# Edge attributes of a graph attention kernel loaded for two groups of edges per transfer

**Profiler page.** One profiled execution on the slowest core, in us unless ns is written; L12 is line 12 of the kernel. 1 busy time (PEld: TensorE's weight loads), 2 busy tenths in 40 slices (PEclk: granted clock), 3 DMA queues, 4 the chain that ended last, 5 costly groups with the idle time before them and its releaser, 6 DMA issues. The chain is left out here.

```text
span 2599.6 us, 50519 instructions
## 1 busy us (share of the span) xinstructions
PE 2273.6 (87%) x12110; PEld 1836.5 (71%) x12110; DVE 2150.6 (83%) x6172; ACT 1932.8 (74%) x4100; POOL 1681.4 (65%) x1791
## 2 busy tenths in 40 slices
PE   6588898898998998989999899988998998989976
PEld 5354577777777777777777777777777777777765
DVE  5378688888888888888888888888888888888877
ACT  4466687777777777777777787777777777777856
POOL 1476466666666666666666666666666666667661
PEclk9799899999999999999999999999999999999998
DMA  9585688888888888888888888888888888888862
GB/s 295 124 192 172 213 260 245 257 258 253 257 258 258 256 253 253 260 256 255 257 262 263 256 258 259 257 250 255 259 256 251 263 255 255 260 255 261 257 222 99
DMA packets 319094, 636.12 MB, mean 245 GB/s; under 512 B 83484, under 2 KB 140944, under 8 KB 319064
## 3 DMA queue, kind: packets, MB, share of 16 engines
q0 software_dynamic: 129840, 418.60, 53.5%
q1 hardware_dynamic: 188232, 214.41, 27.9%
q10 hardware_dynamic: 992, 2.79, 0.3%
HBM read 576.86 MB, written 58.74 MB: 244 GB/s over the span
## 5 line engine op out<-in xcount | busy, mean ns | idle before, releaser
L946 POOL DMA_INDIRECT e_kv<-kv_tab,e_idx x1568 | 1506.3, 961 | 696.8 <-issue 450.3
L1146 DVE TENSOR_TENSOR e_gated<-e_kv,e_gate_ps 128x1024 f32<-128x1024 f32 x788 | 957.1, 1215 | 291.6 <-DMA e_kv<-kv_tab,e_idx 288.5
L1074 ACT ACTIVATE e_gate_ps<-e_gate_ps 128x1024 f32<-128x1024 f32 x786 | 793.4, 1009 | 398.8 <-PE e_gate_ps L1007 391.5
L1006 PE MATMUL e_gate_ps<-wd_hi_lo,high 128*128 128x512 f32 x1572 | 712.3, 453 | 206.3 <-DVE e_gated L1146 204.5
L994 PE MATMUL e_sum_ps<-e_gated,weighed_hot 128*128 128x256 f32 x3168 | 815.7, 380 | 15.2 <-issue 12.9
L994 PEld LDWEIGHTS e_sum_ps<-e_gated,weighed_hot 128*128 128x128 f32 x3168 | 572.1, 190 | 94.6 <-issue 13.7
L1007 PE MATMUL e_gate_ps<-wd_bias,low 128*128 128x512 f32 x1572 | 619.9, 394 | 0.0
L1156 DVE CUSTOM_DVE_ANT_0 e_gated<-e_gated,e_q_ps 128x256 f32<-128x256 f32 x1576 | 589.5, 408 | 2.0 <-PE e_q_ps L1026 1.8
L1090 ACT ACTIVATE weighed_hot<-hot,e_attn 128x128 f32<-128x128 bf16 x1580 | 516.5, 400 | 79.6 <-DVE e_attn L1166 79.2
L1006 PEld LDWEIGHTS e_gate_ps<-wd_hi_lo,high 128*128 128x128 f32 x1572 | 295.6, 188 | 334.0 <-issue 206.8
L1025 PE MATMUL e_q_ps<-q_win,hot_t 128*128 128x256 f32 x1572 | 404.4, 288 | 1.6
(11 more groups left out here) (157 smaller groups left out, 1470.3 us busy)
## 6 DMA issues: line engine op xcount, KB each, us to landing
e_attr<-attr_groups_dram SPq DMA_DIRECT2D x784, 128.0 KB, 4.7
e_kv<-kv_tab,e_idx POOLq DMA_INDIRECT x1568, 5.3
e_q_next<-q_tab SPq DMA_DIRECT2D x98, 256.0 KB, 5.0
sum_tab<-e_sums SPq DMA_DIRECT2D x100, 128.0 KB
e_prior<-sum_tab SPq DMA_DIRECT2D x99, 128.0 KB
kv_tab<-l_kv_out SPq DMA_DIRECT2D x49, 256.0 KB, 4.3
q_tab<-l_q_out SPq DMA_DIRECT2D x49, 256.0 KB, 4.2
sum_tab<-zeros SPq DMA_DIRECT2D x10, 640.0 KB, 6.1
```

Of the source, the lines that this page charges most:

```text
L946: pool.indirect_dma_start(kv[:, k, :], None, kv_tab, bass.IndirectOffsetOnAxis(ap=idx[:, k:k + 1], axis=0)).then_inc(kv_landed[k // G][k % ...
L1006: nc.tensor.matmul(gate_ps[:, k, :], high[:, s % 2, cols], wd_hi_lo[:], start=True, stop=False)
L1074: nc.scalar.activation(gate_ps[:, 2 * p:2 * p + 2, :], gate_ps[:, 2 * p:2 * p + 2, :], ACT.Silu).then_inc(silu_ready[s][p], 1)
L1146: nc.vector.tensor_tensor(gated[:, pair(s, p), :], kv[:, pair(s, p), :], gate_ps[:, 2 * p:2 * p + 2, :], ALU.mult).then_inc(gated_ready[s] ...
```

**Old kernel.**

| | us |
|---|---|
| median of 3 runs | 2596.06 |
| lowest and highest | 2591.96, 2602.01 |
| the profiled execution, its own time | 2601.65 |
| its span in the trace | 2599.6 |
| PE busy | 2273.6 (87%) |
| DVE busy | 2150.6 (83%) |
| ACT busy | 1932.8 (74%) |
| POOL busy | 1681.4 (65%) |
| DMA queue of the gathers, share of the 16 engines | 53.5% |
| DMA queue of the loads and stores, share | 27.9% |

**Reference program.**

```python
q = x_norm @ Wq.T + bq;  k = x_norm @ Wk.T + bk;  v = x_norm @ Wv.T + bv
dk = silu(edge_attr @ Wdk.T + bdk)
dv = silu(edge_attr @ Wdv.T + bdv)
attn = sum(q[dst] * k[src] * dk, axis=1)
attn = silu(attn) * cosine_cutoff(edge_weight)
msg = v[src] * dv * attn[:, None]
agg = segment_sum(msg, dst)
out = agg @ Wo.T + bo
```

**Patch.** The two groups of a pair (0 and 1, 2 and 3) are loaded by one call: two transfers of 256 KB in place of four of 128 KB. Both wait until `low` of both groups is made, and they raise one semaphore for the pair, for which ACT waits ahead of each of the two groups.

```diff
-        attr_landed, idx_landed, q_landed = sems("attr_landed", GROUPS), sems("idx_landed", 2), sem("q_landed")
+        attr_landed, idx_landed, q_landed = sems("attr_landed", GROUPS // 2), sems("idx_landed", 2), sem("q_landed")
...
                 def load_attr(c, t):
+
                     sp.wait_ge(go, 1)
                     sp.wait_ge(low_ready[c], visit.prev)
-                    part = attr_groups[bass.ds(t * (GROUPS * R) + c * R, R), :]
-                    sp.dma_start(attr[0:R, c, :], part).then_inc(attr_landed[c], 16)
-                    sp.dma_start(attr[R:P, c, :], part).then_inc(attr_landed[c], 16)
+                    sp.wait_ge(go, 1)
+                    sp.wait_ge(low_ready[c + 1], visit.prev)
+                    part = attr_groups[bass.ds(t * (GROUPS * R) + c * R, 2 * R), :].rearrange("(g r) n -> r g n", g=2)
+                    sp.dma_start(attr[0:R, c:c + 2, :], part).then_inc(attr_landed[c // 2], 16)
+                    sp.dma_start(attr[R:P, c:c + 2, :], part).then_inc(attr_landed[c // 2], 16)
...
                         load_attr(0, t)
-                        load_attr(1, t)
                         load_idx(0, t)
                         load_attr(2, t)
-                        load_attr(3, t)
...
                 def round_attr(c):
-                    act.wait_ge(attr_landed[c], visit.now32)
+                    act.wait_ge(attr_landed[c // 2], visit.now32)
```

**Predicted.** The prediction took POOL's sixteen gathers a visit to bound the edge stage: 15.4 us gathers, 4.6 us issue idle and 2.5 us landing waits make 22.5 us. Saving 0.04 us over 98 visits, 4 us, gave 2592 us, range 2568 to 2624 us.

**Effect.** The edit cost 6.7% of the run time.

With the change the kernel takes 2774.80 us (median of 8 runs, 2761.15 to 2783.45) against 2600.66 us before (8 runs): 1.0669 times as long, 95% interval 1.0643 to 1.0694. The profiled execution after took 2766.69 us, its span is 2764.5 us.

What follows compares the result with a forecast made beforehand.

Steps and rivals of the forecast that it cites:

- POOL's gathers and their landing set the pace: Edge stage: POOL's sixteen gathers a visit bound it; 15.4 us gathers, 4.6 us issue idle, 2.5 us landing waits.
- no engine waits for attributes: Attribute loads of groups 2 and 3 serve the visit after, so they are not on the path that sets the pace.
- SyncE's four saved issues: SyncE saves four issues of about 0.5 us a visit, worth nothing by themselves, as POOL's index-buffer release holds it.
- groups 0 and 1 would be out about 0.9 us sooner: Attribute loads of groups 0 and 1: two issues in place of four finish some 0.9 us sooner.
- groups 2 and 3 would start about 1.2 us later: Attribute loads of groups 2 and 3: the first half waits for group 3's low part, starting about 1.2 us later.
- their end and q_next would hardly move: The end of the groups 2 and 3 loads and the load of q_next stay near 1308 us.
- the landing waits see the same bytes: POOL's gather waits: one burst slightly earlier, one slightly later, net a few hundredths of a microsecond a visit in favour.
- The gain of 0.04 us a visit for fewer transfers: Attribute loads: fewer transfers to complete, estimated at 0.04 us times 98 visits, 4 us in favour.
- The strongest way to the other side: Denser bursts delay POOL's gathers: 0.15 us on each of two waits adds 29 us, to 2625 us; no own chance given.

**Why the prediction was wrong.**

A visit is one block of edges against one window of nodes, 98 in all. The main cause: POOL, which issues sixteen gathers a visit and sets the pace, waits twice a visit for gathers to land, and the changed attribute loads make the gathers that it waits for land later (over all gathers, 6.2 us at the median instead of 5.3). The first wait comes behind the loads of groups 0 and 1, the second behind those of groups 2 and 3. The two together grew from 2.84 to 4.43 us a visit, 1.59 us times 98 visits = 156 us, and the gather instructions, 969 instead of 961 ns, add 13 us, against 164.9 us between the two spans. Two parts of the change do this:

- The size of one transfer. With 256 KB for groups 0 and 1 only, and the burst's start where it was, the kernel took 2656.36 us, and nearly all of the growth was in the wait behind that burst (1.55 to 2.08 us). With issue spread over the same time and with the same rows, two transfers of 256 KB took 2699.64 us and four of 128 KB took 2615.31 us. With the whole change but each transfer cut to 128 KB, the first wait came back from 2.02 to 1.44 us. Size and number of transfers change together in all of these.
- The late start. Groups 2 and 3 now wait until the low part of group 3 is made, and leave 1.9 us instead of 0.6 us after the load of indices that POOL's release lets go. With the transfers of 128 KB kept and only these waits moved, the kernel took 2668.52 us, and only the wait behind that burst grew (1.29 to 2.06 us; 2.41 with the whole change). That run also moved the burst's end and the load of q_next by 1.1 us, which the change does not. With 64 KB transfers these two moved as far and the start did not, and that wait was 1.62 us; so the late start is the larger part of it, as far as two runs with different sizes can say.

Point by point:

- That POOL's gathers and their landing set the pace was right. The prediction added a visit up from sixteen gathers (15.4 us), idle time put down to issue (4.6 us) and waits for landing (2.5 us); after the change the same sum is 15.5 + 4.6 + 4.0 = 24.1 us, against 24.2 us for a visit. (The 2.84 and 4.43 us above also hold the idle time at these two places that the list of waits puts down to issue.) The other fourteen gathers of a visit stand 0.30 us behind the one before them in both kernels.
- That no engine waits for attributes was right: with the change, too, the list of waits has no line for them. That SyncE's four saved issues are worth nothing in themselves has no run of its own.
- That groups 0 and 1 would be out about 0.9 us sooner was right (1.1 us in the mean), and so was that groups 2 and 3 would start about 1.2 us later (1.3 us in the mean) while their end and q_next would hardly move (q_next goes 3.4 us after the load of the indices in both timelines).
- The step that failed is the one after it: that the landing waits see the same bytes, one burst slightly earlier and one slightly later, for a net of a few hundredths of a microsecond a visit in favour. The same bytes are not the same load on a gather that lands last. The wait behind the burst that went out sooner grew by 0.47 us, and the wait behind the later one by 1.12 us. The gain of 0.04 us a visit for fewer transfers had no row behind it, and no run shows it.
- The strongest way to the other side was named with the right place, denser bursts that delay the gathers POOL waits for, but at 0.15 us a wait, and the range ended where that price ended (2624 and 2625 us). Density is also not what did it in the first wait: spread over more time, the 256 KB transfers cost more (2699.64 against 2656.36 us). Neither the size of a transfer nor the late start had a price of its own.

A mechanism for the size is at hand but not shown, as no trace here has the order in which an engine serves its queues. In the Trainium skill, the page DMA: Bandwidth & Descriptors, section Queues, rings and completion order, says that each DMA engine takes turns between the queues that have work and drains a whole packet of descriptors before it switches. If one transfer's share on an engine is one packet, a transfer of 256 KB holds the turn twice as long against a gather; by that rule, the direction agrees with 2699.64 against 2615.31 us. Whether one share is one packet is not seen here. The same rule would have a further gain from 64 KB transfers, and there the kernel took 2655.20 us: gathers landed in 5.2 us, but the bursts lasted longer and the gather instructions took 985 ns instead of 961.

The same page, section Rules for kernel authors, advises to coalesce many small transfers into one large one, as those under 64 KB are mostly overhead. In this case the measurement decides against going on from 128 to 256 KB: 1.0226 times the time for one burst of two, and 1.0669 for the whole change.

What stays open: how much of the second wait's growth beyond 2.06 us (to 2.41) is size and how much is the quicker issue. The change cut to 128 KB had 2.36 us there, with four issues in 1.8 us in place of about 2.4, so size is not needed for most of it. No run leaves the start of groups 2 and 3 where it was and gives only them 256 KB, and none starts them late without moving something else. Nor is it shown why the gather instructions vary in length.

**What to carry to other kernels.**

When an engine waits for the landing of the last transfers of a batch, list what else is issued on the DMA engines in the microseconds ahead of that wait: the size and the place of those transfers can set the wait, although nobody waits for them and their bytes are the same. Fewer issues on a queue that has time to spare brought no gain here, and a merged transfer starts only when the last of its buffers is free; here 1.3 us of delay and doubled size cost 6.7%. A wait that grows should be read separately at each place in the loop: the mean over both waits would have hidden that two causes were at work.

**What the runs showed of the hardware.**

- Two transfers of 256 KB delay gathers on another queue more when issued 1.4 us apart (first wait 2.53 us) than when issued 0.8 us apart (2.08 us).
- The cost of an issue on SyncE hardly goes with its bytes: 0.60 to 0.68 us for 256 KB in the pattern of the change, 0.47 to 0.56 us for the 128 KB before, 0.47 us for 64 KB (eight in 3.75 us), and 0.35 us for the 256 KB of q_next.
- The mean gather instruction on POOL varied between 956 and 985 ns across these kernels, longest with sixteen transfers of 64 KB a visit. At 1,568 gathers, the 24 ns from 961 to 985 are 38 us.
- The granted TensorE clock over 600 to 2400 us was 1.00 before, in both runs with 256 KB for groups 0 and 1 only and in the run with late 128 KB transfers, 0.98 with the change cut to 128 KB, and 0.95 with the change. PE's longest idle time behind DVE's gating went from 2.5 to 3.3 us. POOL's sum accounts for the time without the clock, and 2699.64 us was reached at 1.00 in that stretch, so the lower clock is not what made the kernel slower.

The columns of this view are the window, its length, the busy time and instructions of PE, PEld, DVE, ACT and POOL, then the granted clock, the DMA share and GB/s; before, and then after.

```profile
600.00:2400.00 1800.00, 1626.02 (x8962) 1339.49 (x8961) 1557.29 (x4403) 1408.32 (x2961) 1230.78 (x1283) 1.00 0.85 257
```

```profile
600.00:2400.00 1800.00, 1572.18 (x8327) 1300.47 (x8325) 1451.33 (x4087) 1307.93 (x2752) 1152.73 (x1191) 0.95 0.82 239
```
